# Expert tiles: token numbers by counting instead of scattered lists, and the result scaled by ScalarE

## What was changed

The scattered lists are gone. The rank matmul now has the mask as its moving operand and gives, per expert (partition) and token (column), the running count inside a block of 128 tokens less the count of the block before; ScalarE copies it out, and it goes through DRAM into `k.ranks`, with the blocks on partitions. `tile_table` works out for each tile where its ranks begin. In `expert_tiles` three small steps find the token numbers of one tile, eight tiles ahead: `mark` (VectorE) compares, `find` (TensorE) multiplies the comparison with the expert's slice of `k.ranks` and so gives every slot the 128 running counts of its own block, and `pick` (VectorE) counts how many lie below the slot's rank. The result is scaled by ScalarE, which takes the multiplication and the copy of the row numbers from VectorE. The transposes of `h` share one PSUM tile where there were two. The router's weights are loaded once instead of twice, so its matmuls have 64 columns instead of 128.

```diff
 constants
-            nc.gpsimd.iota(fill[:].rearrange("p (r c) -> p r c", c=P), [[0, SLOTS // P // P], [1, P]],
-                           base=T, channel_multiplier=0).then_inc(made, 1)
-            sp.dma_start(k.slots.rearrange("(p c) o -> p (c o)", p=P), fill[:].bitcast(U32)).then_inc(stored, 16)
 ...
 token_tiles
-        w_r = sb("w_r", [P, DC, 2, E])
+        w_r = sb("w_r", [P, DC, E])
 ...
+            def store_counts(g, half):
+                sp.wait_ge(counts_kept, g + 1)
+                sp.dma_start(k.counts[bass.ds(SUB * g, SUB)].rearrange("s e t -> e s t"), counts[:, half]) \
+                    .then_inc(counts_stored[half], 16)
+
+            def load_ranks(at, to):
+                sp.dma_start(k.ranks[at:to, :, 0:P], k.counts[at:to]).then_inc(ranks_loaded, 16)
 ...
-            def scatter(g, half, tiles):
-                pool.wait_ge(idx_ready, g + 1)
-                pool.sem_inc(scatter_begun, 1)
-                for s in tiles:
-                    for j in range(TOPK):
-                        pool.indirect_dma_start(k.slots, bass.IndirectOffsetOnAxis(slot_idx[:, half, s, j:j + 1], 0),
-                                                token_idx[:, half, s:s + 1], None).then_inc(scattered[half], 16)
 ...
-            def rank(g):
+            def count(g, half):
                 pe.wait_ge(chosen_ready, g + 1)
-                pe.wait_ge(rank_read, g + 1)
-                for s in range(SUB + 1):
-                    for t in range(min(s + 1, SUB)):
-                        last = nc.tensor.matmul(ps_rank[:, s, :], (k.tri if t == s else k.ones)[:], chosen[:, t, :],
-                                                start=(t == 0), stop=(t == min(s, SUB - 1)))
-                last.then_inc(rank_done, 1)
+                after(pe, counts_kept, g)
+                for s in range(SUB):
 ...
+                    last = nc.tensor.matmul(ps_count[:, s, :], chosen[:, half, s, :], k.tri[:], start=True,
+                                            stop=previous is None)
+                    if previous is not None:
+                        last = nc.tensor.matmul(ps_count[:, s, :], previous, k.neg_tri[:], start=False, stop=True)
+                last.then_inc(counted, 1)
 ...
+            def keep_counts(g, half):
+                act.wait_ge(counted, g + 1)
+                after(act, counts_stored[half], 8 * (g - half))
+                nc.scalar.copy(counts[:, half], ps_count[:]).then_inc(counts_kept, 1)
 ...
-            def place(g, half):
 ...
 tile_table
-            for q in range(Q):
-                pool.indirect_dma_start(lists[:, q, :], None, k.slots.rearrange("(r c) o -> r (c o)", c=P),
-                                        bass.IndirectOffsetOnAxis(list_row[:, q:q + 1], 0)) \
-                    .then_inc(lists_loaded[q], 16)
 ...
+            for i, (at, to) in enumerate(((0, 512), (512, TABLE))):
+                v.wait_ge(spread_out, 2 * i + 2)
+                nc.vector.scalar_tensor_tensor(out=k.begin[:, at:to], in0=k.tile_row[0:NB, at:to], scalar=float(-P),
+                                               in1=ps_begin[i][:, 0:to - at], op0=ALU.mult, op1=ALU.add)
+                nc.vector.tensor_tensor(k.rank[:, at:to], k.rank_row[:, at:to], ps_first[i][:, 0:to - at], ALU.subtract)
 ...
 expert_tiles
-    AHEAD_IDS, AHEAD_X = 7, 5
+    AHEAD_FIND, AHEAD_IDS, AHEAD_X = 8, 7, 5
 ...
-        ps_h = [ps(f"ps_h{i}", [P, FC, P]) for i in range(2)]
+        ps_h = ps("ps_h", [P, FC, P])
+        ps_find = ps("ps_find", [P, P + 2])
 ...
+            def find(i, s):
+                e = pe.snap(entry(pe, i, 0, 2 * WSLOTS * E - 1) // (2 * WSLOTS), min_val=0, max_val=E - 1)
+                pe.wait_ge(marked, i + 1)
+                after(pe, picked, i)
+                nc.tensor.matmul(ps_find[:], past[:, s % 2, :],
+                                 k.ranks[:, bass.ds(e, 1), :].rearrange("j o t -> j (o t)"), start=True,
+                                 stop=True).then_inc(found, 1)
 ...
             def turn_h(i, s):
                 pe.wait_ge(h_made, i + 1)
-                after(pe, hT_low_ready, i - 1)
+                after(pe, hT_low_ready, i)
 ...
                 if exists(i + 1):
                     turn_x(i + 1, (s + 1) % UNROLL)
+                if exists(i + AHEAD_FIND):
+                    find(i + AHEAD_FIND, (s + AHEAD_FIND) % UNROLL)
                 gate_up(i, s)
 ...
+            def scale(i, s, slot):
+                act.wait_ge(y_done, i + 1)
+                nc.scalar.activation(y[:, bass.ds(slot, 1), :].rearrange("p o d -> p (o d)"), ps_y[s % 2][:],
+                                     ACT.Identity, scale=weight[:, s % SHORT:s % SHORT + 1]).then_inc(y_made, 1)
 ...
-            def scale(i, s, slot):
-                v.wait_ge(y_done, i + 1)
-                v.wait_ge(weight_ready, i + 1)
-                after(v, retired, i - YS + 2)
-                nc.vector.tensor_copy(y_ids[:, bass.ds(slot, 1)], all_ids[:, bass.ds(i, 1)])
-                nc.vector.tensor_scalar(y[:, bass.ds(slot, 1), :].rearrange("p o d -> p (o d)"), ps_y[s % 2][:],
-                                        weight[:, s % SHORT:s % SHORT + 1], None, ALU.mult).then_inc(y_made, 1)
+            def mark(i, s):
+                after(v, found, i - 1)
+                nc.vector.tensor_scalar(past[:, s % 2, :], k.slot_row[:], k.begin[:, bass.ds(i, 1)], None,
+                                        ALU.is_ge).then_inc(marked, 1)
+
+            def pick(i, s):
+                v.wait_ge(found, i + 1)
+                nc.vector.tensor_tensor(rest[:, s % 2:s % 2 + 1], k.rank[:, bass.ds(i, 1)],
+                                        ps_find[:, P:P + 1], ALU.subtract)
+                v.drain()
+                nc.vector.scalar_tensor_tensor(out=below[:], in0=ps_find[:, 0:P],
+                                               scalar=rest[:, s % 2:s % 2 + 1], in1=k.last_weight[:], op0=ALU.is_le,
+                                               op1=ALU.mult, accum_out=tokens[:, s % 2:s % 2 + 1])
+                v.drain()
+                nc.vector.tensor_tensor(tile_ids[:, bass.ds(i, 1)], tokens[:, s % 2:s % 2 + 1],
+                                        ps_find[:, P + 1:P + 2], ALU.add).then_inc(picked, 1)
 ...
                 split_low(i, s, 1)
+                if exists(i + AHEAD_FIND):
+                    pick(i + AHEAD_FIND, s)
+                if exists(i + AHEAD_FIND + 1):
+                    mark(i + AHEAD_FIND + 1, s + 1)
                 hidden(i, s)
```

More of the change, by code:

```diff
@@ L59, in constants @@
     with ExitStack() as ctx:
-        fill = ctx.enter_context(nc.sbuf_tensor("fill", [P, SLOTS // P], I32))
+        ahead_i = ctx.enter_context(nc.sbuf_tensor("ahead_i", [NB, NB], I32))
+        ahead = ctx.enter_context(nc.sbuf_tensor("ahead", [NB, NB], F32))
+        left_i = ctx.enter_context(nc.sbuf_tensor("left_i", [NB, P], I32))
+        row_i = ctx.enter_context(nc.sbuf_tensor("row_i", [P, TABLE], I32))
+        rank_i = ctx.enter_context(nc.sbuf_tensor("rank_i", [P, TABLE], I32))
+        slot_i = ctx.enter_context(nc.sbuf_tensor("slot_i", [NB, P], I32))
+        block_i = ctx.enter_context(nc.sbuf_tensor("block_i", [NB, 1], I32))
+        block_f = ctx.enter_context(nc.sbuf_tensor("block_f", [NB, 1], F32))
+        in_group = ctx.enter_context(nc.sbuf_tensor("in_group", [NB, 1], F32))
+        is_first = ctx.enter_context(nc.sbuf_tensor("is_first", [NB, 1], F32))
+        step = ctx.enter_context(nc.sbuf_tensor("step", [NB, 1], F32))
         zeros = ctx.enter_context(nc.sbuf_tensor("zeros", [P, ROW], F32))
@@ L92, in _ @@
             nc.vector.memset(k.wout[:], 0.0).then_inc(dve_made, 1)
[L93 to L96, removed]
-            nc.vector.tensor_copy(k.tile_f[:], k.tile_i[:])
+            nc.vector.memset(k.last_weight[:], 1.0)
+            dve.wait_ge(made, 7)
+            nc.vector.tensor_scalar(ahead[:], ahead_i[:], 0.0, None, ALU.max)
+            nc.vector.tensor_copy(k.left[:], left_i[:])
+            nc.vector.tensor_copy(k.slot_row[:], slot_i[:])
+            nc.vector.tensor_copy(k.tile_row[:], row_i[:])
+            nc.vector.tensor_copy(k.rank_row[:], rank_i[:])
+            nc.vector.tensor_copy(k.tile_f[:], k.tile_i[:])
+            nc.vector.tensor_copy(block_f[:], block_i[:])
+            dve.drain()
+            nc.vector.tensor_scalar(k.last_weight[:, P - 1:P], k.rank_row[:, 0:1], 1.0, None, ALU.add)
+            nc.vector.tensor_copy(k.ahead[:], ahead[:])
+            nc.vector.tensor_scalar(k.is_ahead[:], ahead[:], 1.0, None, ALU.min)
+            nc.vector.tensor_scalar(block_i[:], block_i[:], SUB - 1, None, ALU.bitwise_and)
+            nc.vector.tensor_scalar(is_first[:], block_f[:], 0.0, float((SUB - 1) * L - P), ALU.is_equal, ALU.mult)
+            dve.drain()
+            nc.vector.tensor_copy(in_group[:], block_i[:])
+            dve.drain()
+            nc.vector.tensor_scalar(step[:], in_group[:], 0.0, float(P - SUB * L), ALU.is_equal, ALU.mult)
+            dve.drain()
```

(162 more changed lines are left out.)

113 lines of the change are left out of this document (44 added, 69 removed).

## The computation

```python
x = x + ssm(layernorm(x))            # x: 4 x 2048 x 512, so T = 8192 tokens
x = x + moe(layernorm(x))

def moe(x):                          # E = 64 experts, TOPK = 8, D = 512, F = 256
    topk_w, topk_idx = route(x)      # sigmoid scores, best 4 of 8 groups, best 8 of 64
    sort = argsort(topk_idx.reshape(-1)); tok = sort // TOPK
    g = ragged_dot(x[tok], we_gate); u = ragged_dot(x[tok], we_up)
    o = ragged_dot(silu(g) * u, we_down)
    y = zeros_like(x).at[tok].add(o * w_sorted[:, None])
    return y + (silu(x @ ws_gate) * (x @ ws_up)) @ ws_down
```

## Where the time went without the edit

| | |
|---|---|
| median of three runs | 4,295.11 us |
| profiled execution, its own time / its span | 4,291.87 us / 4,290.0 us |
| PE (TensorE) busy | 3,610.6 us, 84% |
| DVE (VectorE) busy | 2,057.5 us, 48% |
| ACT (ScalarE) busy | 1,297.6 us, 30% |
| POOL (GpSimd) busy | 2,124.3 us, 50% |
| start and first sublayer | 0 to about 300 us |
| token tiles | about 300 to 1,240 us |
| last scatters, tile table, first gather | about 1,240 to 1,353 us |
| expert tiles | about 1,353 to 4,290 us |

### Its profile

How to read it: one execution, slowest core, us unless ns; L and a number is a source line. 1 busy time by engine, 2 the same in 40 slices (tenths; PEclk the granted TensorE clock), 3 DMA queues, 4 the chain that set the end, 5 groups by cost and what they waited for, 6 DMA issues and landing times.

```text
span 4290.0 us, 103285 instructions
## 1 busy us (share of the span) xinstructions
PE 3610.6 (84%) x16365; PEld 2784.7 (65%) x16366; DVE 2057.5 (48%) x4649; ACT 1297.6 (30%) x3439; POOL 2124.3 (50%) x1721
## 2 busy tenths in 40 slices
PE   6727665566623999999999998999999999999996
PEld 3314333333312888888888887888888888888885
DVE  5364333333322455655555554555555455555543
ACT  2212111111101333433344333333333334433431
POOL 1103544544564555555555554555555555555543
PEclk9859878787766999999999999999999999999998
DMA  3422222221102677776677666666766667766754
GB/s 126 112 58 80 52 52 55 47 61 49 46 17 52 129 154 157 168 154 137 149 168 158 141 127 151 144 142 140 163 131 130 144 138 168 158 153 126 170 104 77
DMA packets 225307, 503.21 MB, mean 117 GB/s; under 512 B 55637, under 2 KB 55637, under 8 KB 224362
## 3 DMA queue, kind: packets, MB, share of 16 engines
q0 software_dynamic: 145568, 321.56, 39.6%
q1 hardware_dynamic: 79178, 177.97, 13.4%
q10 hardware_dynamic: 512, 3.15, 0.3%
HBM read 1115.06 MB, written 192.78 MB: 305 GB/s over the span
## 4 chain that ended last, share of the span: by engine, by line
PE 54%; issue 4%; DVE 3%; DMA 3%; ACT 2%; DVEq 2%; ACTq 1%; SPq 0%; POOLq 0%; POOL 0%
PE e_ps_gu L1377 31%; PE e_ps_y L1394 15%; PE e_ps_x L1362 5%; PE e_ps_h L1404 2%; DVE e_w_low L1499 2%; DMA out<-e_y,e_y_ids 2%; ACT e_w_high L1439 1%; DMA e_w_raw<-in_L_ffn_we_down 1%; DVEq L1254 1%; DVE e_y L1527 1%; ACTq L1254 0%; ACT e_silu L1456 0%; SPq L1299 0%; DVEq L1499 0%; DVEq L1526 0%
## 5 line engine op out<-in xcount | busy, mean ns | idle before, releaser
L1336 POOL DMA_INDIRECT out<-e_y,e_y_ids x576 | 984.3, 1709 | 1172.1 <-ACT e_weight L1449 486.6
L642 POOL DMA_INDIRECT slot_tokens<-t_token_idx,t_slot_idx x512 | 493.8, 965 | 455.9 <-DVE token_f L972 306.0
L1377 PE MATMUL e_ps_gu<-e_w_high,e_xT_high 128*128 x2304 | 680.9, 417 | 30.3 <-DVEq L1502 21.7
L1328 POOL DMA_INDIRECT e_x<-token_rows,e_x_ids x576 | 589.9, 1024 | 189.8 <-issue 169.4
L1377 PE MATMUL e_ps_gu<-e_w_high,e_xT_low 128*128 x2304 | 636.5, 398 | 0.0
L1377 PE MATMUL e_ps_gu<-e_w_low,e_xT_high 128*128 x2304 | 635.3, 398 | 0.0
L1519 DVE TENSOR_TENSOR e_h<-e_silu,e_ps_gu 128x256 f32<-128x256 f32 x576 | 242.7, 421 | 741.5 <-ACT e_silu L1456 652.6
L1507 DVE TENSOR_TENSOR e_xT_low<-e_ps_x,e_xT_high 128x512 fp32r<-128x512 f32 x576 | 398.6, 692 | 283.6 <-issue 124.0
L1377 PEld LDWEIGHTS e_ps_gu<-e_w_high,e_xT_low 128*128 128x128 f32 x2304 | 436.2, 189 | 107.4
L1377 PEld LDWEIGHTS e_ps_gu<-e_w_low,e_xT_high 128*128 128x128 f32 x2304 | 436.2, 189 | 105.8
L1377 PEld LDWEIGHTS e_ps_gu<-e_w_high,e_xT_high 128*128 128x128 f32 x2304 | 398.8, 193 | 88.4 <-issue 37.8
(11 more groups left out here) (214 smaller groups left out, 3700.5 us busy)
## 6 DMA issues: line engine op xcount, KB each, us to landing
e_w_raw<-in_L_ffn_we_gate SPq DMA_DIRECT2D x576, 512.0 KB
e_w_raw<-in_L_ffn_we_up SPq DMA_DIRECT2D x576, 512.0 KB
e_w_raw<-in_L_ffn_we_down SPq DMA_DIRECT2D x576, 512.0 KB
a_x<-in_L_attn_x SPq DMA_DIRECT2D x64, 256.0 KB, 3.6
t_x_in<-in_L_attn_x SPq DMA_DIRECT2D x64, 256.0 KB, 2.6
token_rows<-t_xn SPq DMA_DIRECT2D x64, 256.0 KB
out<-t_y_out SPq DMA_DIRECT2D x64, 256.0 KB, 2.0
e_x<-token_rows,e_x_ids POOLq DMA_INDIRECT x576
```

The costliest lines, as they stand in the source:

```text
L642: pool.indirect_dma_start(k.slots, bass.IndirectOffsetOnAxis(slot_idx[:, half, s, j:j + 1], 0), token_idx[:, half, s:s + 1], None).then_in ...
L1328: pool.indirect_dma_start(x[:, s % XS, :], None, k.rows, bass.IndirectOffsetOnAxis(x_ids[:, s:s + 1], 0)) \
L1336: pool.indirect_dma_start(k.out, bass.IndirectOffsetOnAxis(y_ids[:, s:s + 1], 0), y[:, s % YS, :], None, compute_op=ALU.add).then_inc(adde ...
L1377: last = nc.tensor.matmul(ps_gu[s % 2][:], x[:, s % 2, c, :], w[:, c], start=(n == 0), stop=(n == 3 * DC - 1))
```

## Expected

It took scatter standstills to bound the token stage and TensorE, busy 1,535 of 1,550 us, the expert stage: 4,295 - 365 - 48 - 5 + 58 = 3,935 us, range 3,840 to 4,070.

## Measured

The kernel now needs 2.5% less time.

The changed kernel takes 4,184.95 us (median of four runs, 4,182.26 to 4,188.22) against 4,292.85 us (four runs) before: a ratio of 0.9752, 95% interval 0.9731 to 0.9773. It is faster, by 108 us where 360 were forecast, and the time lies outside the range.

A forecast was written before the change was run, and what follows sets the result against it.

The forecast's parts named there:

- the start: Start of the kernel: the fill's iota and store go, minus 5 us.
- the scatters make the other engines of the token stage stand still: Token stage: without 32 scatters per group, fourteen groups go from 60 to about 34 us, minus 365 us.
- The rival: Token stage: standstills belong to the loop's code, only tail and start gain, searches cost more: 4,415 us; slower 0.04.
- GpSimd itself idles: Token stage groups with scatters: GpSimd idles, so scatters cost by what they do to the other engines.
- The row of 27.06 of 30 us: Token stage, group 1, taken as before any scatter: TensorE busy 27.06 of 30 us, clock 1.00, 33.6 us after group 0.
- the tail: Last rank matmul to first expert transpose: from 103 us to an estimated 55, minus 48 us.
- ScalarE can take the scaling: Expert stage: ScalarE, busy 574 of 1,550 us, can take the scaling; a lighter VectorE gains nothing.
- each search costs TensorE 0.1 us a tile: Expert stage: the 130-column search adds 0.1 us of TensorE a tile, 576 times, plus 58 us.
- nothing else of the search would be felt: Expert stage: the sum holds only the search's plus 58 us, with nothing for its register load and waits.
- a way to a slower kernel: Expert stage: each search's register load and waits cost TensorE 0.3 us a tile, plus 173 us; slower 0.04.
- the three terms ahead of the expert stage: Before the expert stage: token groups minus 365 us, tail minus 48, start minus 5.

## Review

### Why the prediction was wrong

The main cause of the outcome: the start, the token stage and its tail gained 441 us, much as forecast, and the search of token numbers, put into the expert loop, gave 338 us back, where 58 were forecast. With the search taken out of the loop and all else kept (later tiles reuse the row numbers of the first eight), the kernel took 3,844 us against 4,185 us. Its expert stage took 2,926 us, against 2,937 us before the change and 3,275 us with it. Of these 348 us that the search costs, 175 come with its matmul on TensorE, and 173 with VectorE's mark and pick and the waits on them.

- That the scatters make the other engines of the token stage stand still, and that without them a group would go from 60 to about 34 us: the size came out. A group takes 34.9 us inside the loop, TensorE is busy 55 of 60 us and its granted clock rose from 0.84 to 1.00; the stretch shortened by 377 us (forecast 365). The rival, that the standstills belong to the loop's code and would stay, is ruled out for the loop as it now stands. For the scatters speaks the trace of before: from 410 to 425 us GpSimd scattered and the three other engines did under 1 us of work each. VectorE's placing, which left with the scatters, took it only about 2 us a group. But no run has the scatters alone put back or taken out, so their part is argued and not shown, and how a scatter would stop the other engines stays open.
- That GpSimd itself idles in such a group, so that the scatters cost only by what they do to the others: this left something out. Their busy time is 31 of 60 us, but they begin about 1.27 us apart, and from the first start to the last of a group's 32 40.3 us pass. An estimate from this is that GpSimd's own series would have held a group at 40 us or more even with no standstill. The row of 27.06 of 30 us, read as time before any scatter, has five scatters in it, from 384.4 us on; the 33.6 us of group 1 has none.
- That the tail would shrink by 48 us and the start by 5: they shrank by 59 and 4 us.
- That ScalarE can take the scaling and that a lighter VectorE gains nothing: right. With the scaling back on VectorE and the search kept, the time was 0.9737 of the time before, against 0.9752 for the change, and the intervals of the two overlap.
- That each search costs TensorE 0.1 us a tile: this is the step that failed. The price was taken from a row of 64-column bf16 matmuls that follow one another with operands of 128 rows; by its columns the search would cost 0.115 us at that price. The search matmul has 64 rows and stands alone among matmuls of 128. With TensorE's matmul alone in the loop, waiting for nothing, the expert stage took 175 us more than with none, 0.30 us a tile, and the regular step went from 4.91 to 5.28 us. With a fixed expert, so without the register load, it stayed at 5.28 us. With the operands filled up to 128 rows it fell to 5.02 us: 0.11 us more than with no search, near the forecast's 0.1, and 76 us over the stage, where 58 were forecast. So the 64 rows account for 99 of the 175 us. The load itself takes much the same with 128 rows as with 64 (0.108 against 0.093 us); what the timeline shows lost is its overlap with the matmuls before it, and that of the next load with it. The Trainium skill, "TensorEngine Tiling (Array Packing)", under Tiling Modes, has it that "Changing tiling mode (not just tile) drains the TensorE"; the lost overlap fits this, as far as a matmul whose record has 64*128 among 128*128 is such a change, at 0.26 us of the regular step. The Trainium skill's "TensorE: Matmul & The Clock Gate", in the section on LDWEIGHTS, says that the time of a load goes by columns and not by rows; the two loads here, 15% apart, nearly agree.
- That nothing else of the search would be felt: this failed as well. The prediction named its register load and waits only as a way to a slower kernel, at 0.3 us a tile together, and put them at nothing in the sum. That the matmul alone cost 0.30 us a tile is chance: without the register load the stage was 4 us shorter, and the waits come on top. The search runs eight tiles ahead of the gather, but its three steps pass from engine to engine with one tile between them. VectorE marks only behind the splitting of new weights, and TensorE waited at the search with the current tile's gate and up matmuls behind it, up to 4.2 us at once. Mark, pick and their waits cost 173 us. With the search matmul moved behind the gate and up matmuls and all else kept, the kernel took 4,033 us, its expert stage 155 us less than with the change, and TensorE's waits for the mark fell from 75 to 1 us in 2,500 us. By that rate they are about 99 us of the whole stage, an estimate. What makes up the rest of the 173 us is not shown; some of it may be the clock, 0.54 in the 3.5 us after one such wait.

Together: 3,935 us forecast; the three terms ahead of the expert stage were 23 us better than forecast, and the expert stage 280 us worse.

### What to carry to other kernels

Price a small matmul put into a full TensorE stream by its seam, and not by its columns alone: here one with 64 rows among matmuls of 128 cost 0.37 us a step, and the same one filled up with zeros to 128 rows 0.11 us. A stage that runs many tiles ahead can still hold up the present one if the hand-over between its own steps has only one tile of slack; put its instruction in an engine's order behind the urgent work. Work on an engine that looks half idle, such as 32 small scatters a group, may cost the stage nearly half its time: add up such a series from first to last and not by busy time alone, and compare a group before it starts with one after.

### What was not expected of the hardware

The rows of the search matmul's two operands decided whether weight loads overlapped: 64 rows gave a seam of 0.73 us, 128 rows 0.50 us, with the same columns, type and place. And with 32 indirect DMAs of 128 four-byte writes a group, which kept GpSimd busy about half the time, a group took 60 us; with them and VectorE's placing gone it takes 34.9 us.
